# One transpose instead of two for each expert, the inner norm on ScalarE, and the next layer ahead of the third up product

## The chip, the cores and the metric

The kernel runs on one core of a Trainium2 chip. The metric is the device time of one execution in microseconds (us). Five engines work side by side, each on its own list of instructions in order, and meet at semaphores: PE (TensorE, matrix products), ACT (ScalarE), DVE (VectorE), POOL (GpSimd) and SP (SyncE, which issues the DMAs).

## The reference, cut to what matters

```python
x = x + _layernorm(_L0_attn_ref(_layernorm(x), ...))      # layer 1: gated attention, 4 batches of 1024 tokens
x = x + _layernorm(_L0_ffn_ref(_layernorm(x), ...))       # layer 2

def _L0_ffn_ref(x, ...):                                  # x is the normalised input, D = 256
    x_attn = _layernorm(x, ln_g, ln_b) @ attn_w + attn_b + x
    g = x_attn.reshape(2, 8, tpe, 256)                    # 8 experts, 512 tokens each
    h = gelu(g @ w1[e] + b1[e])                           # 256 -> 1024
    y = h @ w2[e] + b2[e]                                 # 1024 -> 256
    return gelu(y @ next_w + next_b)
```

All of it is fp32. The layer normalises twice: the outer norm gives x, the inner norm is taken of x again. Both subtract the same mean of a token and differ only in the factor that they multiply with, one number for each token.

## The kernel before, in words

An fp32 product is made of three products of rounded parts: a value is split into a high part (rounded to the 4-byte type `fp32r`) and a low part (the rest), and `product` (lines 56 to 61) does weights-low by data-high, weights-high by data-low, weights-high by data-high. So every operand needs a high part, made on ACT, and a low part, made on DVE or POOL from the value and the high part.

Layer 1 runs batch by batch (functions `stage1` and `stage2` on each engine) and stores its result, x2, in DRAM. It is the first 390 us and the change touches only the last `stage2`, in whose 16 steps n expert 0 is prepared. Layer 2 runs expert by expert, 0 to 7; experts 0 and 1 are written out, 2 to 6 are a loop (`Fori`), 7 is written out. The order of work is written by hand: each engine has its own function `expert` with a loop over f, the 8 blocks of 128 hidden features, and calls to small functions at certain f.

For expert e, in the order in which the data flows:

- SP loads 512 rows of x2 into `xf` (`load_x`), and the weights (`load_w1`, `load_w2`).
- DVE takes mean and variance (`xstats`), POOL makes the factors of the outer and the inner norm from them (`factors`, seven operations of 4 elements a partition, among them two powers).
- DVE makes `l5`, the inner norm (`inner`); ACT makes `x4`, the outer norm (`outer`). Tokens stand on partitions there.
- PE transposes both (`turn`, eight 128x128 transposes for `l5`, eight for `x4`), so that features stand on partitions. ACT reads the transposed `l5` twice, with gain and shift, as high part and as value (`turned`, four operations), and the transposed `x4` with the bias into `xa`. DVE takes the low part (`l5_low`).
- PE multiplies with the attention weights (`attn`, 12 products of 512 columns); DVE adds the result to `xa` (`xa_sum`); ACT and DVE split it (`xa_high`, `xa_low`).
- PE does `up` for f = 0 to 7 (6 products each); ACT applies gelu twice (`hidden`: high part and value) and DVE takes the low part (`h_low`). PE does `down` for f (6 products), the last two f by output half (`down_last`). ACT reads y twice (`y_evict`: high part and value), DVE takes the low part (`y_low`), and PE does the `next_layer` (24 products of 256 columns).
- DVE adds the bias (`next_bias`), ACT applies gelu (`gelu_out`), DVE takes statistics (`gstats`), POOL makes the factor, DVE normalises (`gnorm`), POOL adds the residual (line 642, 128x1024), SP stores.
- The weights are split in quarters ahead of their use: high parts on ACT (`w1_high`, `w2_high`), low parts of w1 on DVE (`w1_low`), of w2 on POOL (`w2_low`).

These overlap: while PE does the ups and downs of expert e, the other engines prepare expert e+1 and finish e-1. PE's order in an expert e from 1 to 6 is: up 0 (still in e-1), up 1, up 2, down 0, next layer of e-1, up 3, down 1, up 4, down 2, turn `l5` of e+1, up 5, down 3, up 6, down 4, turn `x4` of e+1, up 7, attn of e+1, down 5, the last downs, up 0 of e+1. Two PSUM banks take the results of `up` in turn, so up f waits until ACT has read up f-2:

```python
pe.wait_ge(h_staged, KF * e + max(f - 1, 0))
```

## Time and profile before

| | us |
|---|---|
| median of 3 runs | 641.96 |
| lowest and highest | 641.71, 642.32 |
| the profiled execution: its own time | 640.66 |
| its span, first to last instruction | 638.7 |
| PE busy | 617.3 (97% of the span) |
| DVE, ACT, POOL busy | 498.0, 402.9, 310.6 |
| granted clock of TensorE, mean | 0.997 of full speed |

The page gives busy time by engine; matmuls are pipelined and their ends are modelled, so the distance from one start to the next says what a product costs, not its duration. The profiled execution took 1.3 us less than the median. Its span is 2.0 us shorter than its own time.

### The profile page before, as it was taken

How to read it: one execution, taken by the hardware profiler on the slowest of the kernel's cores; microseconds unless marked ns; L12 is line 12 of the kernel's file. 1: busy time of each engine (PE TensorE's matmuls, PEld its weight loads, DVE VectorE, ACT ScalarE, POOL GpSimd, SP SyncE). 2: the span in 40 equal slices, each digit the busy share in tenths (PEclk: the TensorE clock that was granted, in tenths of full speed). 3: DMA queues.
4: the chain of work that ended last, by engine and by line, in shares of the span. 5: the costliest groups of instructions: out<-in, count | busy, mean ns of one | idle time of the engine just before them, and what ended most of it. 6: DMA issues, size and time to landing. Idle time of an engine off the chain costs nothing.

```text
span 638.7 us, 9929 instructions
## 1 busy us (share of the span) xinstructions
PE 617.3 (97%) x3068; PEld 516.3 (81%) x3068; DVE 498.0 (78%) x921; ACT 402.9 (63%) x698; POOL 310.6 (49%) x341
## 2 busy tenths in 40 slices
PE   8988999999999999999999999999999999999994
PEld 7766788878888878888878888888888888888783
DVE  6789957899967889867989778686777777776755
ACT  4684436674626682727583446688787888787853
POOL 5577403775404875214874003855555453536332
PEclk9999999999999999999999999999999999999998
DMA  7103001104002013001014013343334333434202
GB/s 263 57 1 100 0 1 34 34 1 131 2 1 66 2 34 99 0 0 66 0 56 142 1 55 128 111 122 131 103 128 144 118 131 104 152 122 148 66 1 99
DMA packets 39872, 47.18 MB, mean 74 GB/s; under 512 B 2080, under 2 KB 36640, under 8 KB 39840
## 3 DMA queue, kind: packets, MB, share of 16 engines
q1 hardware_dynamic: 39136, 45.85, 22.0%
q10 hardware_dynamic: 704, 0.93, 0.6%
q8 instruction: 16, 0.26, 0.2%
q14 instruction: 16, 0.13, 0.1%
HBM read 38.00 MB, written 8.78 MB: 73 GB/s over the span
## 4 chain that ended last, share of the span: by engine, by line
PE 75%; DVE 8%; ACT 7%; issue 5%; POOL 3%; DMA 1%; ACTq 0%; SPq 0%; DVEq 0%; POOLq 0%
PE A L59 16%; PE A L61 16%; PE A L60 16%; PE W L59 8%; PE W L61 8%; PE W L60 8%; PE W L1785 2%; ACT y_hi L976 2%; DMA xin<-in_x 1%; DVE kt L1242 1%; ACT h L966 1%; DVE kn_lo L1228 1%; ACT y L977 1%; PE W L1571 1%; ACT kn_hi L786 1%
## 5 line engine op out<-in xcount | busy, mean ns | idle before, releaser
L786 ACT ACTIVATE kn_hi<-kt 128x512 fp32r<-128x512 f32 x64 | 40.5, 632 | 110.4 <-DVE kt L1242 110.3
L59 PE MATMUL A<-kn_hi,v_lo 128*128 128x512 f32 x256 | 101.1, 395 | 3.7 <-DVE kn_lo L1228 3.6
L60 PE MATMUL A<-kn_lo,v_hi 128*128 128x512 f32 x256 | 99.8, 390 | 0.0
L61 PE MATMUL A<-kn_hi,v_hi 128*128 128x512 f32 x256 | 99.8, 390 | 0.0
L647 POOL TENSOR_TENSOR w_lo<-w_raw,w_hi 128x512 fp32r<-128x512 f32 x32 | 46.0, 1439 | 58.2 <-ACT w_hi L993 58.2
L1417 DVE TENSOR_TENSOR h_lo<-h,h_hi 128x512 fp32r<-128x512 f32 x64 | 51.7, 811 | 26.5 <-ACT h L966 26.4
L965 ACT ACTIVATE h_hi<-A,b1c 128x512 fp32r<-128x512 f32 x64 | 45.2, 706 | 34.3 <-PE A L61 34.3
L1228 DVE TENSOR_TENSOR kn_lo<-kt,kn_hi 128x512 fp32r<-128x512 f32 x64 | 51.6, 807 | 15.1 <-ACT kn_hi L786 12.4
L59 PEld LDWEIGHTS A<-kn_hi,v_lo 128*128 128x128 f32 x256 | 48.0, 188 | 18.6 <-DVE kn_lo L1228 6.9
L1237 DVE SCALAR_TENSOR_TENSOR kt<-W,bias 128x512 f32<-128x512 f32 x64 | 43.8, 684 | 22.2 <-PE W L61 22.1
L564 POOL TENSOR_TENSOR ave<-amv,eps 128x4 f32<-128x4 f32 x8 | 4.4, 545 | 107.8 <-DVE amv L1178 107.8
L61 PEld LDWEIGHTS A<-kn_hi,v_hi 128*128 128x128 f32 x256 | 48.1, 188 | 10.2
L60 PEld LDWEIGHTS A<-kn_lo,v_hi 128*128 128x128 f32 x256 | 48.1, 188 | 9.6
L59 PE MATMUL A<-xa_hi,w_lo 128*128 128x512 f32 x128 | 51.9, 406 | 2.1 <-ACT h L966 2.0
L1242 DVE SCALAR_TENSOR_TENSOR kt<-kt 128x512 f32<-128x512 f32 x64 | 51.9, 811 | 0.2
L59 PE MATMUL A<-h_hi,w_lo 128*128 128x512 f32 x128 | 49.9, 390 | 0.4 <-DVE h_lo L1417 0.4
L60 PE MATMUL A<-xa_lo,w_hi 128*128 128x512 f32 x128 | 50.0, 391 | 0.0
L61 PE MATMUL A<-xa_hi,w_hi 128*128 128x512 f32 x128 | 49.9, 390 | 0.0
L61 PE MATMUL A<-h_hi,w_hi 128*128 128x512 f32 x128 | 49.9, 390 | 0.0
L60 PE MATMUL A<-h_lo,w_hi 128*128 128x512 f32 x128 | 49.8, 389 | 0.0
L966 ACT ACTIVATE h<-A,b1c 128x512 f32<-128x512 f32 x64 | 45.3, 707 | 0.0
L642 POOL TENSOR_TENSOR xr<-xr,g 128x1024 f32<-128x1024 f32 x7 | 22.7, 3238 | 28.9 <-DVE g L1394 28.9
(229 smaller groups left out, 1785.6 us busy)
## 6 DMA issues: line engine op xcount, KB each, us to landing
w_raw<-in_w SPq DMA_DIRECT2D x16, 1024.0 KB, 5.3
xres<-in_x SPq DMA_DIRECT2D x8, 512.0 KB, 3.5
x_dram<-xres SPq DMA_DIRECT2D x8, 512.0 KB, 3.0
xf<-x_dram SPq DMA_DIRECT2D x16, 256.0 KB, 3.7
xr<-x_dram SPq DMA_DIRECT2D x16, 256.0 KB, 2.9
out<-xr SPq DMA_DIRECT2D x14, 256.0 KB, 2.3
xin<-in_x SPq DMA_DIRECT2D x3, 1024.0 KB, 5.7
xin<-in_x SPq DMA_DIRECT2D x2, 256.0 KB, 3.6
```

Of the source, the lines that this page charges most:

```text
L59: nc.tensor.matmul(out, w_lo, x_hi, start=start, stop=False)
L60: nc.tensor.matmul(out, w_hi, x_lo, start=False, stop=False)
L61: return nc.tensor.matmul(out, w_hi, x_hi, start=False, stop=stop)
L642: nc.gpsimd.tensor_tensor(xr[:, :, :], xr[:, :, :], g[:, :, :], ALU.add).then_inc(out_ready, 1)
L647: nc.gpsimd.tensor_tensor(w2_lo[:, ks, :], w2_raw[:, ks, :], w2_hi[:, ks, :].bitcast(f32), ALU.subtract).then_inc(w2_ready, 1)
L786: nc.scalar.activation(kn_hi[:, n % KR, :], kt[:, n % 2, :], ACT.Copy).then_inc(kn_hi_ready, 1)
L965: nc.scalar.activation(h_hi[:, f % HR, :], HB[f % 2][:, :], ACT.Gelu, bias=b)
L966: nc.scalar.activation(h32[:, f % 2, :], HB[f % 2][:, :], ACT.Gelu, bias=b).then_inc(h_staged, 1)
L1228: nc.vector.tensor_tensor(kn_lo[:, n % KR, :], kt[:, n % 2, :], kn_hi[:, n % KR, :].bitcast(f32), ALU.subtract).then_inc(kn_ready, 1)
L1237: nc.vector.scalar_tensor_tensor(kt[:, n % 2, :], W[n % 2][:, :], S ** -0.5, bias[:, c0:c0 + HALF], ALU.mult, ALU.add).then_inc(t_ready, 1)
L1242: nc.vector.scalar_tensor_tensor(kt[:, n % 2, :], kt[:, n % 2, :], 0.0, kt[:, n % 2, :], ALU.max, ALU.mult).then_inc(kn_staged, 1)
L1417: nc.vector.tensor_tensor(h_lo[:, f % HR, :], h32[:, f % 2, :], h_hi[:, f % HR, :].bitcast(f32), ALU.subtract).then_inc(h_ready, 1)
```

## The change

It makes only one transpose of each expert's rows. `l5` is (x - mean) times the inner factor, the outer norm is (x - mean) times the outer factor, so the transposed outer norm is the transposed `l5` times the ratio of the factors. That ratio is one number for each token, and tokens stand in the columns after the transpose: POOL computes it (`factors`, now nine operations), SP stores the 512 numbers in DRAM and loads them as one row into all partitions (`store_ratio`, `load_ratio`), one expert ahead, and DVE multiplies the transposed `l5` in PSUM with that row (`x4_turned`). `xstats` and `factors` therefore run two experts ahead. The bias of the attention product is added in `xa_sum`.

`inner` moves from DVE to ACT, to f = 2, and `outer` is gone. `turn` stands at f = 3. `y_evict` becomes `y_high`: ACT writes the high part alone, and DVE's `y_low` reads y from PSUM and adds the bias itself. The next layer stands ahead of up 2. `gnorm` moves from f = 5 to f = 6, and POOL's `result` comes behind `factors`. In expert 0, the statistics of the last attention rows move from `stage2` into f = 0. The core of the diff:

```diff
+        def turn_bank(e, k):
+            return M[k]
+        def attn_bank(e, d):
+            return M[d] if is_first(e) else M[KH + d]
...
+        def before(e, f):
+            return 0 if is_first(e) and f == 0 else KF * e + f - 1
...
+            def store_ratio(e):
+                wait_apart(sp, (x0_loaded, 16), (ratio_ready, e + 1), (ratio_loaded, 16 * e))
+                with nc.allow_non_contiguous_dma(reason="512 floats, one for each token"):
+                    sp.dma_start(ratios_v, ratio[:, :, 0]).then_inc(ratio_stored, 16)
+            def load_ratio(e):
+                wait_apart(sp, (x0_loaded, 16), (ratio_stored, 16 * (e + 1)), (x4T_ready, 2 * e))
+                sp.dma_start(ratio_row[:, :], ratios.partition_broadcast(P)).then_inc(ratio_loaded, 16)
...
+            with sp.Fori(2, NX - 2) as e:
+                load_x(e + 2)
                 load_w1(e + 1)
                 load_w2(e + 1)
+                store_ratio(e + 2)
                 store(e - 1)
+                load_residual(e)
+                load_ratio(e + 2)
...
+                pool.wait_ge(l5_ready, e)
+                pool.wait_ge(ratio_stored, 16 * e)
...
+                nc.gpsimd.tensor_tensor(e5[:, :, :], zero[:, 0:TH, :], xmv[:, :, 0:1], ALU.subtract
+                                        ).then_inc(eln_steps, 1)
...
-                nc.gpsimd.tensor_tensor(e4[:, :, :], e3[:, :, :], mhalf[:, 0:TH, :], ALU.pow).then_inc(e4_ready, 1)
+                pool.wait_ge(eln_steps, n + 4)
+                nc.gpsimd.tensor_tensor(e4[:, :, :], e3[:, :, :], mhalf[:, 0:TH, :], ALU.pow).then_inc(eln_steps, 1)
                 nc.gpsimd.tensor_tensor(e2[:, :, :], e1[:, :, :], mhalf[:, 0:TH, :], ALU.pow).then_inc(eln_steps, 1)
-                pool.wait_ge(eln_steps, n + 4)
-                nc.gpsimd.tensor_tensor(e5[:, :, :], xmv[:, :, 0:1], e2[:, :, :], ALU.mult).then_inc(eln_steps, 1)
-                pool.wait_ge(eln_steps, n + 5)
-                nc.gpsimd.tensor_tensor(e6[:, :, :], zero[:, 0:TH, :], e5[:, :, :], ALU.subtract
...
+                pool.wait_ge(eln_steps, n + 6)
+                nc.gpsimd.tensor_tensor(e6[:, :, :], e5[:, :, :], e4[:, :, :], ALU.mult).then_inc(e4_ready, 1)
+                nc.gpsimd.tensor_tensor(e7[:, :, :], e3[:, :, :], e4[:, :, :], ALU.mult).then_inc(eln_steps, 1)
+                pool.wait_ge(eln_steps, n + 7)
+                nc.gpsimd.tensor_tensor(ratio[:, :, :], e7[:, :, :], e2[:, :, :], ALU.mult).then_inc(ratio_ready, 1)
...
-                if not last:
-                    factors(e + 1)
                 if first:
                     rates(B - 1, 1)
                 w2_low(e, 3)
+                if not first:
+                    result_rate(e - 1)
+                if ahead:
+                    factors(e + 2)
...
+            def inner(e):
+                act.wait_ge(e4_ready, e + 1)
+                act.wait_ge(etr_done, 2 * e)
...
                 for t in range(TH):
-                    last = nc.scalar.activation(x4[:, t, :], xf[:, t, :], ACT.Identity, bias=e6[:, t, :],
-                                                scale=e2[:, t, :])
...
-                act.wait_ge(etr_done, 4 * e + m + 1)
-                if m >= KH:
-                    act.wait_ge(xa_ready, 2 * e)
-                    nc.scalar.activation(xa[:, k, :], bank(e, m)[:, :], ACT.Identity,
-                                         bias=col[:, C_AB + k:C_AB + k + 1]).then_inc(x4T_ready, 1)
...
-                act.wait_ge(h_ready, KF * e + max(f - 1, 0))
+                act.wait_ge(h_ready, before(e, f))
...
-            def y_evict(e, d):
...
-                nc.scalar.activation(y32[:, d, :], Y[d][:, :], ACT.Identity, bias=b).then_inc(y_staged, 1)
+                nc.scalar.activation(y_hi[:, d, :], Y[d][:, :], ACT.Identity, bias=b2c[:, bass.ds(e * KH + d, 1)]
+                                     ).then_inc(y_staged, 1)
...
+                        if not first:
+                            w1_high(e, 2)
...
+                        if not first:
                             w1_high(e, 3)
-                        w2_high(e, 2)
+                        w2_high(e, 3)
+                        if not last:
+                            inner(e + 1)
...
                     if f == 3 and not first:
                         gelu_out(e - 1)
...
-                    if f == 4:
-                        outer(e + 1)
-                    if f == 5:
+                    if f == 3 and not last:
                         turned(e + 1, 0)
                         turned(e + 1, 1)
+                    if f == 6 and not last:
                         w1_high(e + 1, 0)
-                    if f == 6:
-                        turned(e + 1, 2)
...
-            def inner(e):
...
-                    last = nc.vector.tensor_scalar(l5[:, t, :], xf[:, t, :], xmv[:, t, 0:1], e4[:, t, :],
-                                                   ALU.subtract, ALU.mult)
...
+            def x4_turned(e, k):
+                dve.wait_ge(l5_staged, 2 * e + k + 1)
+                dve.wait_ge(ratio_loaded, 16 * (e + 1))
+                nc.vector.tensor_tensor(xa[:, k, :], turn_bank(e, k)[:, :], ratio_row[:, :], ALU.mult
+                                        ).then_inc(x4T_ready, 1)
...
-                nc.vector.tensor_tensor(xa[:, d, :], M[d][:, :], xa[:, d, :], ALU.add).then_inc(xa_staged, 1)
+                nc.vector.scalar_tensor_tensor(xa[:, d, :], attn_bank(e, d)[:, :], col[:, C_AB + d:C_AB + d + 1],
+                                               xa[:, d, :], ALU.add, ALU.add).then_inc(xa_staged, 1)
...
-                nc.vector.tensor_tensor(y_lo[:, d, :], y32[:, d, :], y_hi[:, d, :].bitcast(f32),
-                                        ALU.subtract).then_inc(y_ready, 1)
+                nc.vector.scalar_tensor_tensor(y_lo[:, d, :], Y[d][:, :], b2c[:, bass.ds(e * KH + d, 1)],
+                                               y_hi[:, d, :].bitcast(f32), ALU.add, ALU.subtract
+                                               ).then_inc(y_ready, 1)
...
-                    if f == 0 and not last:
-                        xstats(e + 1)
...
+                    if f == 2 and not first:
+                        w1_low(e, 3)
+                        dve.wait_ge(out_ready, e - 1)
+                        next_bias(e - 1, 0)
+                        next_bias(e - 1, 1)
...
-                    if f == 4 and not first:
+                    if f == 3 and not first:
                         gstats(e - 1)
-                    if f == 5 and not last:
-                        l5_low(e + 1)
-                    if f == 5 and not first:
+                    if f == 3 and not last:
+                        l5_low(e + 1, 0)
+                        l5_low(e + 1, 1)
+                        x4_turned(e + 1, 0)
+                        x4_turned(e + 1, 1)
+                    if f == 5 and ahead:
+                        xstats(e + 2)
+                    if f == 6 and not first:
                         gnorm(e - 1)
-                    if last:
-                        continue
-                    if f == 2:
-                        inner(e + 1)
-                    if f == 6:
+                    if f == 6 and not last:
                         w1_low(e + 1, 0)
...
-                pe.wait_ge(h_staged, KF * e + max(f - 1, 0))
+                pe.wait_ge(h_staged, before(e, f))
...
-                    pe.wait_ge(y_staged, 2 * e)
+                    pe.wait_ge(y_ready, 2 * e)
...
                 for f in range(KF):
+                    if f == 2 and not first:
+                        next_layer(e - 1)
                     if f:
                         up(e, f)
...
                     if f >= 2:
                         down(e, f - 2)
-                    if f == 2 and not first:
-                        pe.wait_ge(x4T_ready, 2 * (e + 1))
-                        next_layer(e - 1)
-                    if last:
-                        continue
-                    if f == 4:
-                        pe.wait_ge(xa_staged, 2 * (e + 1))
+                    if f == 3 and not last:
...
                         turn(e + 1, 0)
                         turn(e + 1, 1)
-                    if f == 6:
-                        pe.wait_ge(g_biased, 2 * e)
-                        turn(e + 1, 2)
-                        turn(e + 1, 3)
```

On ACT, in an expert of the loop, around the inner norm (`x_56` and `l_56` are `x4` and `l5`, `h_74` is the value of the hidden block, `l_hi` and `l5T` the transposed parts, `w_hi` the weights' high parts). Before:

```order
L965 ACTIVATE h_hi<-A,b1c 128x512
L966 ACTIVATE h_74<-A,b1c 128x512
L993 ACTIVATE w_hi<-w_raw 128x512
L965 ACTIVATE h_hi<-A,b1c 128x512
L966 ACTIVATE h_74<-A,b1c 128x512
L982 ACTIVATE g<-g 128x512 x2
L965 ACTIVATE h_hi<-A,b1c 128x512
L966 ACTIVATE h_74<-A,b1c 128x512
L934 ACTIVATE x_56<-xf,e 128x256 x4
L965 ACTIVATE h_hi<-A,b1c 128x512
L966 ACTIVATE h_74<-A,b1c 128x512
L950 ACTIVATE l_hi<-W,col 128x512
```

Of the change:

```order
L1003 ACTIVATE h_hi<-A,b1c 128x512
L1004 ACTIVATE h_74<-A,b1c 128x512
L1025 ACTIVATE w_hi<-w_raw 128x2x256
L1030 ACTIVATE w_hi<-w_raw 128x512
L974 ACTIVATE l_56<-xf,e 128x256 x4
L1003 ACTIVATE h_hi<-A,b1c 128x512
L1004 ACTIVATE h_74<-A,b1c 128x512
L1019 ACTIVATE g<-g 128x512 x2
L988 ACTIVATE l_hi<-W,col 128x512
L989 ACTIVATE l5T<-W,col 128x512
```

Each piece begins with the hidden block of f = 2. Between it and that of f = 3 there was one weight copy; now there are two and the four operations of the norm.

On POOL, in expert 1 (`e` are the factors, `xr` the rows of the residual and the result). Before:

```order
L619 TENSOR_TENSOR e<-xmv,eps 128x4
L621 TENSOR_TENSOR e<-e,eps 128x4
L623 TENSOR_TENSOR e<-e,xmv 128x4
L625 TENSOR_TENSOR e<-e,mhalf 128x4
L626 TENSOR_TENSOR e<-e,mhalf 128x4
L628 TENSOR_TENSOR e<-xmv,e 128x4
L630 TENSOR_TENSOR e<-zero,e 128x4
L647 TENSOR_TENSOR w_lo<-w_raw,w_hi 128x512
L637 TENSOR_TENSOR g<-gmv,eps 128x4
L639 TENSOR_TENSOR g<-g,mhalf 128x4
L642 TENSOR_TENSOR xr<-xr,g 128x1024
```

Of the change:

```order
L678 TENSOR_TENSOR g<-g,mhalf 128x4
L656 TENSOR_TENSOR e<-xmv,eps 128x4
L657 TENSOR_TENSOR e<-zero,xmv 128x4
L660 TENSOR_TENSOR e<-e,eps 128x4
L662 TENSOR_TENSOR e<-e,xmv 128x4
L664 TENSOR_TENSOR e<-e,mhalf 128x4
L665 TENSOR_TENSOR e<-e,mhalf 128x4
L667 TENSOR_TENSOR e<-e 128x4
L668 TENSOR_TENSOR e<-e 128x4
L670 TENSOR_TENSOR ratio<-e 128x4
L683 TENSOR_TENSOR xr<-xr,g 128x1024
```

The factors stood ahead of a weight part and of the rate of the result; now all nine stand right ahead of the large addition.

## Rows read from the trace of the kernel before

**Rows 1.** The page: busy time by engine, and the landing time of weight loads.

```profile
PE 617.3 (97%) x3068; PEld 516.3 (81%) x3068; DVE 498.0 (78%) x921; ACT 402.9 (63%) x698; POOL 310.6 (49%) x341
...
w_raw<-in_w SPq DMA_DIRECT2D x16, 1024.0 KB, 5.3
```

**Rows 2.** Timeline of PE, expert 3: start us, duration us, engine, line, operation.

```profile
485.06 0.50 PE L59 MATMUL A<-xa_hi,w_lo 128*128 128x512 f32 x1 [0.28 <-ACT h L966]
...
487.93 0.28 PE L59 MATMUL W<-nw_hi,y_lo 128*128 128x256 f32 x1
...
490.81 0.40 PE L59 MATMUL A<-xa_hi,w_lo 128*128 128x512 f32 x1
...
502.38 0.39 PE L61 MATMUL A<-h_hi,w_hi 128*128 128x512 f32 x1
502.61 1.03 PE L1785 MATMUL W<-ident,x 128*128 128x128 f32 x8
...
503.72 0.40 PE L60 MATMUL A<-xa_lo,w_hi 128*128 128x512 f32 x1
...
514.15 0.39 PE L61 MATMUL A<-xa_hi,w_hi 128*128 128x512 f32 x1
514.82 0.50 PE L59 MATMUL A<-xa_hi,w_lo 128*128 128x512 f32 x1 [0.28 <-ACT h L966]
```

**Rows 3.** Timeline of ACT, the same expert.

```profile
492.48 0.69 ACT L965 ACTIVATE h_hi<-A,b1c 128x512 fp32r<-128x512 f32 x1 [2.56 <-PE A L61]
...
493.64 1.15 ACT L982 ACTIVATE g<-g 128x512 f32<-128x512 f32 x2
...
496.36 2.07 ACT L934 ACTIVATE x<-xf,e 128x256 f32<-128x256 f32 x4
...
499.98 0.78 ACT L950 ACTIVATE l_hi<-W,col 128x512 fp32r<-128x512 f32 x1
...
502.63 0.66 ACT L988 ACTIVATE w_hi<-w_raw 128x512 fp32r<-128x512 f32 x1
```

**Rows 4.** Timeline of PE, expert 0.

```profile
399.76 0.39 PE L59 MATMUL A<-h_hi,w_lo 128*128 128x512 f32 x1
...
407.03 1.06 PE L1785 MATMUL W<-ident,l 128*128 128x128 f32 x8 [0.29 <-DVE l L1386]
```

**Rows 5.** Timeline of POOL, expert 0.

```profile
394.83 2.55 POOL L647 TENSOR_TENSOR w_lo<-w_raw,w_hi 128x512 fp32r<-128x512 f32 x2 [9.23 <-ACT w_hi L993]
```

**Rows 6.** Timeline of POOL, end of expert 2.

```profile
475.19 3.30 POOL L642 TENSOR_TENSOR xr<-xr,g 128x1024 f32<-128x1024 f32 x1 [4.58 <-DVE g L1394]
478.46 1.75 POOL L647 TENSOR_TENSOR w_lo<-w_raw,w_hi 128x512 fp32r<-128x512 f32 x1
```

**Rows 7.** Timeline of DVE, the same stretch.

```profile
475.54 0.69 DVE L1444 TENSOR_TENSOR w_lo<-w_raw,w_hi 128x512 fp32r<-128x512 f32 x1
...
477.34 1.70 DVE L1417 TENSOR_TENSOR h_lo<-h,h_hi 128x512 fp32r<-128x512 f32 x1
```

**Rows 8.** Timeline of POOL, expert 3: five of the seven factor operations.

```profile
489.58 0.64 POOL L619 TENSOR_TENSOR e<-xmv,eps 128x4 f32<-128x4 f32 x1
...
491.50 1.34 POOL L625 TENSOR_TENSOR e<-e,mhalf 128x4 f32<-128x4 f32 x1
492.82 1.03 POOL L626 TENSOR_TENSOR e<-e,mhalf 128x4 f32<-128x4 f32 x1
493.93 0.26 POOL L628 TENSOR_TENSOR e<-xmv,e 128x4 f32<-128x4 f32 x1
494.27 0.85 POOL L630 TENSOR_TENSOR e<-zero,e 128x4 f32<-128x4 f32 x1
```

**Rows 9.** Timeline of DVE, expert 7.

```profile
619.79 1.38 DVE L1394 TENSOR_SCALAR g<-g,gmv 128x256 f32<-128x256 f32 x4 [0.91 <-POOL g L639]
...
623.62 0.96 DVE L1417 TENSOR_TENSOR h_lo<-h,h_hi 128x512 fp32r<-128x512 f32 x1 [1.85 <-ACT h L966]
```

**Rows 10.** Timeline of PE, expert 7.

```profile
624.73 0.47 PE L59 MATMUL A<-h_hi,w_lo 128*128 128x512 f32 x1 [0.40 <-DVE h_lo L1417]
```

More of the change, by code:

```diff
@@ L425, in _ @@
                 sp.dma_start(nb_row[:, r, :], nbias.partition_broadcast(P)).then_inc(nb_loaded, 16)
+            load_x(1)
+            store_ratio(0)
+            load_ratio(0)
             sp.wait_ge(qk_done, 16 * B)
@@ L428, in _ @@
             sp.dma_start(nw_raw[:, :, :], nw.rearrange("(k p) n -> p k n", p=P)).then_inc(nw_loaded, 16)
-            load_x(1)
+            store_ratio(1)
             load_w1(1)
+            load_ratio(1)
+            load_x(2)
             store_half(0)
@@ L648, in w2_low, with expert @@
                                         ALU.subtract).then_inc(w2_ready, 1)
-            def expert(e, first, last):
+            def expert(e, first, last, ahead):
                 if first:
@@ L993, in w2_high, with expert @@
                 nc.scalar.activation(w2_hi[:, ks, :], w2_raw[:, ks, :], ACT.Copy).then_inc(w2_hi_ready, 1)
-            def expert(e, first, last):
+            def expert(e, first, last, ahead):
                 for f in range(KF):
@@ L1352, in stage2 @@
                             xa_low(0)
-                    if n == (13 if ahead else 14):
+                    if n == 13 and ahead:
                         astats(b, 0)
@@ L1445, in w1_low, with expert @@
                                         ALU.subtract).then_inc(w1_ready, 1)
-            def expert(e, first, last):
+            def expert(e, first, last, ahead):
                 for f in range(KF):
@@ L1850, in next_layer, with expert @@
                     last.then_inc(next_done, 1)
-            def expert(e, first, last):
+            def expert(e, first, last, ahead):
                 if first:
```

240 lines of the change are left out of this document (113 added, 127 removed).

## The prediction

> **What bounds the kernel now.** I read the page first: PE is busy for 97% of the span, the next engine for 78% [rows 1]. So only two things can shorten the kernel: less work on PE, or fewer of its stops. Next the timeline of PE in one expert [rows 2]. A product of 512 columns starts 0.23 us after the one before it, six of them (an up or a down) are 1.36, the 24 of the next layer run from 487.93 to 490.81, which is 2.88. Eight transposes start at 502.61, and the second product behind them starts at 503.72, 1.11 later instead of 0.23: a group of eight costs 0.88. And at 514.15 the expert's only stop stands: the first product of up 2 starts 0.67 behind the last of up 1, where 0.23 is the pace, so 0.44 is wait, for ACT's second gelu of block 0. That first product also takes 0.50 instead of 0.39, so I price the stop at 0.55. From up 2 of expert 3 (485.06) to up 2 of expert 4 (514.82) a period is 29.76. Everything between is PE at its pace: 108 products of 512 columns, 24 of 256, two groups of transposes, one stop.
>
> The last question is who will be late when PE gets faster. For that I need ACT [rows 3], and DVE against POOL [rows 6 to 8].
>
> **A clock for the new expert.** I count from the start of up 0 and put PE's new order on it: up 0 at 0, up 1 at 1.36, next layer at 2.72, up 2 at 5.60, down 0 at 6.96, up 3 at 8.32, down 1 at 9.68, transposes due at 11.04. ACT starts a hidden block 1.67 after up starts (490.81 to 492.48 [rows 2, 3]), is free 1.16 later (to 493.64), and the second gelu ends 1.28 after the first began.
>
> *The stop before up 2* goes. Block 0 is ready at about 2.95, and up 2 comes at 5.60. The next layer, which now comes first, needs y's low part. ACT reads y's second half at 0.3, done at 1.0 with one operation where there were two, DVE then takes some 0.7, what its operations of 512 columns take in these rows [rows 7] (the new form reads PSUM and adds a bias, which no row here shows in this place; 0.6 to 1.0 leaves the term alone): 1.7, or 2.3 if a weight part on DVE is late, against 2.72. Seven experts (1 to 7), 0.55 each: **-3.8**.
>
> *Transposes.* One group of eight less for each of the eight experts, all on PE's path: 8 x 0.88 = **-7.0**.
>
> *Expert 0's stop*: its transposes waited for DVE's inner norm, itself behind POOL's factors; at 407.03 PE had sat 0.29 behind a modelled end, which itself lies 0.16 behind the next start at full pace (0.39 - 0.23), so 0.45 [rows 4]. The factors of expert 1 are now made in the last `stage2`: **-0.45**.
>
> *A new stop before the transposes.* ACT's order after block 2 is [block, two weight copies, four norm operations]. Block 2 starts at 5.60 + 1.67 = 7.27, ACT is free at 8.43, a weight copy from SBUF costs like a gelu from SBUF, of which two take 1.15 together [rows 3], so I count 0.52 for each, and the norm starts at 9.47. Four such operations on the same shapes take 2.07 (`outer` at 496.36 [rows 3]), so `l5` is there at 11.55 and PE, which is due at 11.04, loses 0.53. Six experts (1 to 6): **+3.2**. Behind it ACT does block 3, the two gelus, and the four reads of the transposed rows (499.98 to 502.63, 2.65): 11.45 + 1.16 + 1.05 + 2.65 = 16.3, then block 4, staged at 17.6. Up 6 needs that at 17.9. DVE's chain there, statistics, two low parts, two products with the ratio row, is done at about 18.9 with the low part of block 4; down 4 is due at 19.3. Both hold with 0.3, so I put nothing there.
>
> *DVE against POOL.* At 475.19 POOL was to start the addition, but DVE's weight part ran to 476.23; the addition ended at 478.49, 2.26 later. DVE's `h_low`, which needs 0.6, was issued at 477.34 inside it and ended at 479.04: it had to wait for POOL. POOL's next weight part, from 478.46, ended 1.17 after that, at 480.21 [rows 6, 7]. They exclude each other when both read two SBUF tensors. Small ones too: POOL's e at 489.58 took 0.64, at 493.93 only 0.26 [rows 8]. So it matters when POOL's addition, now behind nine factor operations, meets DVE's `xa_low`, on which up 0 waits. DVE's new `xstats` at f = 5 ends at 21.4. Seven operations took 489.58 to 495.12, 5.5 us [rows 8]. Without waits a power takes 1.03 (492.82) and the others 0.3 with their gap, so nine take between 4.2 and 7.1. I take 6: while they run, DVE has as many two-tensor operations as before. The addition then starts at 27.4. DVE's two `xa_low` are at 25.7 and 26.4 and end at 27.1, up 0 is due at 28.8: no loss. It holds DVE's weight part until 29.7, `y_low` ends at 31.0, the next layer is due at 31.5: no loss either. Expert 6 has no factors, so there the addition starts at 23.9, delays a `h_low` and lets a weight part in between the `xa_low`: **+0.5** (0 to 1).
>
> *Expert 0*: the statistics of the last attention rows and their rates come ahead of the first w2 parts on POOL (394.83 before [rows 5]). They may end at the due time of down 0 (399.76 before, 0.88 earlier now [rows 4]): **+0.2** (0 to 0.8).
>
> *The tail.* In expert 7 `gnorm` came ahead of the low part of block 6, at 619.79; now it comes behind it and ends about 1.6 later, at 622.8. The addition then holds DVE until 625.1; `h_low` of block 7, issued at 623.62, ended at 624.58 and will end at 625.75 [rows 9], and PE, which resumed at 624.73 [rows 10], stands 1.2 longer, on the path to the end. One ACT operation less ahead of the last `y_low` gives 0.15 back: **+1.05** (0 to 1.2).
>
> *Taken at nothing.* The ratio's store and load have about ten us between `factors` and their use. SP waits longer at `store_ratio`, with only the store of the result and the next residual behind it. The w1 load, now behind `load_x`, which waits for the norm, goes out near 12.6 and lands 5.3 later [rows 1]; ACT wants it at 20.7. Without that 3 us of cover a late load would delay block 7 one for one. In `stage2`, DVE's added work in n = 12 and 13 ends before PE's attn of expert 0.
>
> **Sum**: -3.8 - 7.0 - 0.45 + 3.2 + 0.5 + 0.2 + 1.05 = -6.3. Against the profiled execution (640.66) that is 634.4; against the median, which is 1.3 higher, 635.7. A period would be 29.76 - 0.88 - 0.55 + 0.53 = 28.86.
>
> **The rivals.** (A) *ACT is not late*: the norm is there when PE arrives and the tail's collision stays out. Then 641.96 - 6.3 - 3.2 - 1.05 = 631.4. For it speaks that 0.53 is a small difference of long sums (11.55 against 11.04), and that a later next layer or a slower up on PE would close it; against it, that every part of ACT's sum is a duration of the same form in the same stage, in order on one engine.
>
> (B) *One more small stop each expert*, at up 6, down 4 or before up 0 (the addition slips between the two `xa_low`: it would hold the second to 29.3, 0.5 late). 0.5 x 5 = 2.5: 638.2. The margins of 0.3 speak for it.
>
> (C) *The addition comes first*: the factors take 4.2, not 6, and the addition starts at 25.6, right ahead of the first `xa_low`. Held until 27.9, that ends at 28.5; POOL's weight part goes next, to 29.6; the second ends at 30.3. Up 0 is 1.5 late plus 0.1 of slow start, in six experts, 9.6 instead of the 0.5 above: -6.3 - 0.5 + 9.6 = +2.8, 644.8. It decides where `xstats` plus factors end before 25.7. The Trainium skill, SBUF — State Buffer, section "SBUF: two separate sides", gives the pair of ports to whichever starts first, for the whole instruction; by that rule this is what happens as soon as the addition starts first. The one overlap here [rows 6, 7] agrees.
>
> (D) *Nothing comes of it*, as PE waits elsewhere for what it no longer does: within 1 us of 641.96. Against it stands that PE's only stop in an expert has one cause.
>
> **Chances.** A 0.13, forecast 0.55 (634 to 637.4), B 0.17, C 0.09, D 0.06. Range: A's 0.13 reaches down to 631.4; I set 632.0, and up 640.5, which takes in B and leaves out C, D and the lower edge of A. A measurement tells 0.2% (1.3 us) from no change. Faster: the forecast, A and B, 0.86. Same: D and a part of C, 0.07. Slower: most of C, 0.07.
>
> **What would show it.** Right: L1785's transposes x64 instead of x128 on PE; a period near 28.9; no wait of PE before up 2, and a wait for ACT's norm before each group of transposes, near 0.3 to 0.5; POOL's 1024-column addition starting after the second `xa_low`; the last `h_low` ending near 1 us behind ACT. Wrong: PE waiting for DVE's `xa_lo` at up 0 (C or B), for `h_lo` at down 4, for `y_lo` at the next layer, or no wait for the norm (A).

## The result and the profile after

The changed kernel takes 635.27 us (median of 4 runs, 634.77 to 636.34) where the kernel before takes 641.84 (640.94 to 642.32): a ratio of 0.9911 with a 95% interval of 0.9899 to 0.9924, so 6.6 us faster. Run once more, later, it took 637.16 beside 640.96 for the kernel before, so 3.8 us faster (`again`, below). Its profiled execution took 634.79, with a span of 633.0 (638.7 before).

The page of the kernel after: busy time by engine, then three DMA issues (KB each, median us to landing). They answer to [rows 1]; the result's store landed in 2.3 us before, and the ratio's row is new.

```profile
PE 609.9 (96%) x3004; PEld 509.7 (81%) x3004; DVE 493.1 (78%) x905; ACT 386.2 (61%) x664; POOL 309.2 (49%) x357
...
w_raw<-in_w SPq DMA_DIRECT2D x16, 1024.0 KB, 8.0
...
out<-xr SPq DMA_DIRECT2D x14, 256.0 KB, 8.4
...
ratio_row<-ratios SPq DMA_DIRECT2D x8, 256.0 KB, 4.9
```

The page of the kernel before has for the result's store:

```profile
out<-xr SPq DMA_DIRECT2D x14, 256.0 KB, 2.3
```

PE is 7.4 us less busy, and it still bounds the kernel. But look at the stores: 8.4 us for a quarter of a megabyte. The prediction had put the ratio's transfers at nothing.

Timeline of PE, experts 3 and 4, against [rows 2]: start us, duration us, engine, line, operation.

```profile
489.57 0.39 PE L61 MATMUL A<-h_hi,w_hi 128*128 128x512 f32 x1
490.33 1.09 PE L1811 MATMUL W<-ident,l 128*128 128x128 f32 x8 [0.37 <-ACT l L974]
491.18 0.48 PE L59 MATMUL A<-xa_hi,w_lo 128*128 128x512 f32 x1
...
519.21 0.55 PE L1811 MATMUL W<-ident,l 128*128 128x128 f32 x3 [0.37 <-ACT l L974]
```

One group of eight transposes is left (the last row counts three of its eight, as the window shown ends inside the group). The stop before up 2 is gone. A new one stands ahead of the transposes, 0.76 from the last product's start where the pace is 0.23: 0.53. From 490.33 to 519.21 a period is 28.88; the prediction said 28.86. ACT shows the stop's cause in the same stretch, against [rows 3]: the norm (`inner`) starts behind two weight copies, and ends when PE goes on.

```profile
487.17 0.63 ACT L1025 ACTIVATE w_hi<-w_raw 128x512 fp32r<-128x512 f32 x1
487.69 0.63 ACT L1030 ACTIVATE w_hi<-w_raw 128x512 fp32r<-128x512 f32 x1
488.21 2.07 ACT L974 ACTIVATE l<-xf,e 128x256 f32<-128x256 f32 x4
```

POOL in expert 3, against [rows 6, 8], first and last factor operation, then the addition:

```profile
500.30 0.40 POOL L656 TENSOR_TENSOR e<-xmv,eps 128x4 f32<-128x4 f32 x1 [4.18 <-DVE xmv L1412]
...
505.45 0.56 POOL L670 TENSOR_TENSOR ratio<-e 128x4 f32<-128x4 f32 x1
505.97 2.39 POOL L683 TENSOR_TENSOR xr<-xr,g 128x1024 f32<-128x1024 f32 x1
508.32 1.74 POOL L688 TENSOR_TENSOR w_lo<-w_raw,w_hi 128x512 fp32r<-128x512 f32 x1
```

And DVE's two `xa_low` there:

```profile
504.49 1.47 DVE L1444 TENSOR_TENSOR xa_lo<-xa,xa_hi 128x512 fp32r<-128x512 f32 x2
```

They end at 505.96, and the addition starts at 505.97. The nine factor operations took 5.7 us. The last of them started 0.96 behind `xa_low`, and a part of that is being held by it: this is the whole distance to rival C, in which the addition comes first.

The tail, against [rows 9, 10]: DVE, POOL and PE of expert 7.

```profile
614.62 1.38 DVE L1419 TENSOR_SCALAR g<-g,gmv 128x256 f32<-128x256 f32 x4
616.73 2.27 DVE L1449 TENSOR_TENSOR h_lo<-h,h_hi 128x512 fp32r<-128x512 f32 x1 [0.73 <-ACT h L1004]
```

```profile
616.08 2.37 POOL L683 TENSOR_TENSOR xr<-xr,g 128x1024 f32<-128x1024 f32 x1 [5.58 <-DVE g L1419]
```

```profile
617.04 0.39 PE L61 MATMUL A<-h_hi,w_hi 128*128 128x512 f32 x1
619.14 0.47 PE L59 MATMUL A<-h_hi,w_lo 128*128 128x512 f32 x1 [1.71 <-DVE h_lo L1449]
```

`gnorm` comes behind block 6, the addition starts ahead of the last `h_low`, and PE stands 2.10 - 0.23 = 1.87 (0.57 before).

Last, SyncE's DMA issues from expert 2 to 3. Before, the residual was issued 3.1 us after the result's store:

```profile
478.52 0.92 SPq L405 DMA_DIRECT2D out<-xr  x2
481.63 1.08 SPq L400 DMA_DIRECT2D xr<-x_dram  x2
```

After:

```profile
477.19 0.37 SPq L403 DMA_DIRECT2D ratios<-ratio  x1
479.65 0.97 SPq L425 DMA_DIRECT2D out<-xr  x2
488.79 0.97 SPq L420 DMA_DIRECT2D xr<-x_dram  x2
489.96 0.34 SPq L407 DMA_DIRECT2D ratio_row<-ratios  x1
...
492.05 0.37 SPq L411 DMA_DIRECT2D w_raw<-in_w  x1
```

Now it is 9.1 us, and the row's load stands behind it. It goes out 0.37 us before the expert's transposes. Between the end of the factors (477.13) and DVE's first product with the row (495.78) are 18.6 us: 2.5 pass until the result's store goes out, 9.1 until the residual, 1.2 until the row's load and 4.8 until it has landed. So 1.0 is left, and 0.55 to 0.85 in experts 2, 4 and 5, of the ten that I had counted. In expert 6 the row landed 0.59 after DVE wanted it. I call that a late row below.

### The profile page after: what moved, and what is told of

Read it like the earlier page. It is cut to its first block, busy times and chain, and to the rows that moved or that the text cites. A ratio compares the mean times of both kernels' runs of the same rounds, so it can differ in the third digit from the quotient of the medians.

```text
span 633.0 us, 9662 instructions
## 1 busy us (share of the span) xinstructions
PE 609.9 (96%) x3004; PEld 509.7 (81%) x3004; DVE 493.1 (78%) x905; ACT 386.2 (61%) x664; POOL 309.2 (49%) x357
## 4 chain that ended last, share of the span: by engine, by line
PE 76%; DVE 7%; ACT 7%; issue 3%; DMA 3%; POOL 3%; SPq 0%; ACTq 0%; POOLq 0%; DVEq 0%
PE A L59 15%; PE A L61 15%; PE A L60 15%; PE W L59 10%; PE W L61 10%; PE W L60 10%; DVE kt L1274 1%; DMA out<-xr 1%; DVE kn_lo L1260 1%; ACT l L974 1%; ACT h L1004 1%; PE W L1811 1%; DMA ratio_row<-ratios 1%; PE W L1606 1%; DMA xin<-in_x 1%
## 5 line engine op out<-in xcount | busy, mean ns | idle before, releaser
L1449 DVE TENSOR_TENSOR h_lo<-h,h_hi 128x512 fp32r<-128x512 f32 x64 | 48.1, 760 | 45.3 <-ACT h L1004 40.4
L1260 DVE TENSOR_TENSOR kn_lo<-kt,kn_hi 128x512 fp32r<-128x512 f32 x64 | 51.7, 807 | 14.8 <-ACT kn_hi L830 12.1
L59 PE MATMUL A<-xa_hi,w_lo 128*128 128x512 f32 x128 | 50.6, 396 | 0.1
L59 PE MATMUL W<-ow_hi,o_lo 128*128 128x256 f32 x128 | 36.0, 281 | 0.0
```

Source lines behind the costliest of these rows:

```text
L59: nc.tensor.matmul(out, w_lo, x_hi, start=start, stop=False)
L1260: nc.vector.tensor_tensor(kn_lo[:, n % KR, :], kt[:, n % 2, :], kn_hi[:, n % KR, :].bitcast(f32), ALU.subtract).then_inc(kn_ready, 1)
L1449: nc.vector.tensor_tensor(h_lo[:, f % HR, :], h32[:, f % 2, :], h_hi[:, f % HR, :].bitcast(f32), ALU.subtract).then_inc(h_ready, 1)
```

## The experiments

Twelve kernels ran. "Before" was 640.77 to 640.96 beside them.

| kernel | us, median (range) | ratio to before, 95% |
|---|---|---|
| order_alone | 637.6 (636.8 to 638.9) | 0.9954 (0.9941 to 0.9966) |
| next_back | 641.2 (639.6 to 642.2) | 1.0002 (0.9993 to 1.0011) |
| copies_early | 637.5 (636.4 to 638.7) | 0.9942 (0.9929 to 0.9955) |
| add_first | 659.7 (657.0 to 661.7) | 1.0289 (1.0266 to 1.0311) |
| norm_on_dve | 647.9 (643.2 to 649.5) | 1.0084 (1.0056 to 1.0111) |
| turn_twice | 647.7 (646.4 to 649.6) | 1.0097 (1.0082 to 1.0111) |
| tail | 643.6 (638.3 to 646.5) | 1.0041 (1.0021 to 1.0061) |
| copies_tail | 642.1 (638.2 to 644.9) | 1.0015 (0.9997 to 1.0033) |
| again | 637.2 (635.9 to 639.4) | 0.9948 (0.9932 to 0.9963) |
| pieces | 638.3 (637.7 to 638.7) | 0.9962 (0.9949 to 0.9974) |
| fix_both | 630.4 (630.3 to 630.6) | 0.9837 (0.9824 to 0.9850) |
| fix_place | 630.8 (629.3 to 631.1) | 0.9835 (0.9820 to 0.9850) |

**order_alone**: the kernel before, with only the next layer moved ahead of up 2.

```diff
 for f in range(KF):
+    if f == 2 and not first:
+        pe.wait_ge(x4T_ready, 2 * (e + 1))
+        next_layer(e - 1)
     if f:
         up(e, f)
```

> The kernel before with one edit: the next layer ahead of the third up product. My account: the stop of 0.55 ahead of up 2 goes seven times (-3.8), and y's low part, made from four ACT operations here, comes just when PE wants it, so up to 0.1 is lost each time: 638.0 to 638.8. Rival (the stop only moves, to the wait for y's low part): PE waits for DVE y_lo ahead of the next layer by 0.3 or more, 640 to 641.8.

It gave 3.3 us of the 3.8 that the stop before up 2 was priced at. The spans of the two traces, counted from up 0 of expert 0, also differ by 3.3. So this part works without the rest of the change.

**next_back**: the changed kernel with the next layer behind down 0 again.

```diff
-    if f == 2 and not first:
-        next_layer(e - 1)
     if f:
         up(e, f)
     if f >= 2:
         down(e, f - 2)
+    if f == 2 and not first:
+        next_layer(e - 1)
```

> The changed kernel with one edit: the next layer back behind down 0. My account: a stop of 0.2 to 0.35 comes back ahead of up 2 (block 0 is ready at 2.95, up 2 due at 2.72) in seven experts, +1.4 to +2.4, but block 2 starts 2.9 earlier, so the norm is there when PE wants to transpose and the 0.5 stop goes in six experts, -3.0: 633.7 to 634.7, a little below the changed kernel's 635.3. Rival (the order was worth its 3.8 in this kernel too): 639.

My account failed here. The stop before up 2 came back (0.24 to 0.39 in seven experts) and the one ahead of the transposes went, as expected. But PE now waited for `xa_low` at up 0 in three experts, and in expert 6 for a `h_low` behind a row that was 3.0 late (the other `h_low` is the tail's). PE's waits from expert 0 on, in us in total, times, longest:

```profile
PE A L59 <- DVE xa_lo L1444: 3.8, 3, 1.4
PE A L59 <- DVE h_lo L1449: 3.4, 2, 1.7
```

**copies_early**: ACT's fourth weight copies behind block 1, so that the norm isn't late. It should remove the +3.2.

```diff
 if f == 1:
     if not first:
         w1_high(e, 2)
     w2_high(e, 2)
+    if not first:
+        w1_high(e, 3)
+        w2_high(e, 3)
 if f == 2:
-    if not first:
-        w1_high(e, 3)
-    w2_high(e, 3)
+    if first:
+        w2_high(e, 3)
```

> The changed kernel with one edit: ACT makes the fourth weight copies behind block 1, in its idle 1.5 us, and not between block 2 and the norm. My account: the norm starts 1.04 earlier, the stop ahead of the transposes goes in six experts, and block 4 is 1.0 earlier, so none comes at up 6: 632.3. Rival (ACT's sum is the bound, the stop moves to up 6 or down 4): 634.5 to 635.3.

The stop ahead of the transposes went in every expert, and the kernel was no faster: 637.5, where the changed kernel had 635.3 and, in `again`, 637.2. DVE and POOL at the end of expert 4:

```profile
537.04 3.64 DVE L1446 TENSOR_TENSOR xa_lo<-xa,xa_hi 128x512 fp32r<-128x512 f32 x2
```

```profile
537.17 0.61 POOL L670 TENSOR_TENSOR ratio<-e 128x4 f32<-128x4 f32 x1
537.73 2.40 POOL L683 TENSOR_TENSOR xr<-xr,g 128x1024 f32<-128x1024 f32 x1
```

The addition got in between the two `xa_low` (3.64 instead of 1.47), and up 0 was 0.55 to 0.75 late, in three of six experts; in one more it was 1.35 late, and there a late row had cost PE 2.17 before. The reason: `xa_low` hangs on PE's products, the factors on ACT's reads and DVE's statistics. Count from the start of the transposes. `xa_low` starts at 14.1 with the stop and without it. POOL's last factor operation, where `xa_low` doesn't hold it, starts at 14.8 with the stop (in `again`, below) and at 13.7 to 14.2 without it (here and in copies_tail). The first factor operation tells the same, 10.0 with the stop and 9.5 without: ACT then isn't behind, and DVE's statistics come earlier. PE's stop was what kept POOL behind DVE.

**add_first**: POOL's addition ahead of the factors.

```diff
-if ahead:
-    factors(e + 2)
-if first:
-    finish(B - 1, 1)
-else:
-    result(e - 1)
+if first:
+    if ahead:
+        factors(e + 2)
+    finish(B - 1, 1)
+else:
+    result(e - 1)
+    if ahead:
+        factors(e + 2)
```

> The changed kernel with one edit: POOL does the large addition of a result ahead of the nine factor operations. My account (POOL's addition and DVE's two-tensor operations exclude each other): as in expert 6, the addition starts behind gnorm and holds h_low of block 7, and PE stops 0.5 at the last downs, now in six experts instead of one: +2.4, 637.7, with h_low taking some 2 us. Rival (they do not exclude each other, expert 6's stop has another cause): 635.3 and h_low 0.7.

22 us above what I gave it, and the collision is not why. SyncE and DVE around expert 4:

```profile
485.47 0.37 SPq L403 DMA_DIRECT2D ratios<-ratio  x1
486.04 0.97 SPq L425 DMA_DIRECT2D out<-xr  x2
498.11 0.97 SPq L420 DMA_DIRECT2D xr<-x_dram  x2
499.27 0.34 SPq L407 DMA_DIRECT2D ratio_row<-ratios  x1
```

```profile
504.05 1.29 DVE L1434 TENSOR_TENSOR xa<-W,ratio_row 128x512 f32<-128x512 f32 x2 [3.03 <-DMA ratio_row<-ratios]
```

The result's store, now right behind the ratio's, took 12 us; the row came late in five experts (17.6 us of DVE's waits), and each late row makes the next factors late. The ratio's way round, factors, store, row, product with it, statistics, factors, had become the bound: 33.0 to 34.4 us from one late product with the row to the next, and 33.4 to 34.0 from one expert's transposes to the next in three cases (31.7 in the last). The stop of 0.5 at the last downs, which I had expected, came in none of the six experts.

**norm_on_dve**: the four norm operations on DVE, behind block 2's `h_low`, ACT's gone.

```diff
 h_low(e, f)
+if f == 2 and not last:
+    inner(e + 1)
```

> The changed kernel with the inner norm back on DVE, behind the low part of block 2. My account: ACT's four operations were what PE waited for ahead of the transposes, in six experts, 0.5 each; DVE has l5 ready at 10.6 of the expert's clock, PE is due at 11.04: -3.0, 632.3. Rival (another thing holds the transposes, or DVE is now late with the chain of f = 3): 634.5 to 636.5, with a wait of PE for DVE l or h_lo.

The edit itself was no cure: on DVE the four took 2.32 to 2.35 and ended no sooner, so PE's stop ahead of the transposes stayed (0.43 to 0.53), expert 0 got one of 2.60, and late rows gave three stops of 1.35 to 1.69. One of 3.49 stood ahead of a group of transposes in expert 4. Its source is on ACT: the first gelu of block 2 starts 4.68 after up 2 starts instead of 1.68, so 3.0 late, and the profile shows nothing that ACT waited for in that time.

**turn_twice**: every transpose done twice, to price them.

```diff
-for t in range(TH):
+for t in list(range(TH)) * 2:
```

> The changed kernel with every transpose done twice into the same place. My account: PE's own work is the bound, so eight groups of eight cost what the removed ones saved, 0.79 to 0.88 each: +6.3 to +7.0, 641.6 to 642.3. Rival (transposes were covered by waits for other engines): under +3, below 638.5.

The price is right. Timeline of PE:

```profile
496.46 1.97 PE L1811 MATMUL W<-ident,l 128*128 128x128 f32 x16 [0.37 <-ACT l L974]
498.18 0.48 PE L59 MATMUL A<-xa_hi,w_lo 128*128 128x512 f32 x1
```

Sixteen take 1.72 to the next product, eight took 0.85: 0.87 for a group, 7.0 for eight. But the span grew by 14.8 against the changed kernel's, not by 7.0 (this execution was the slowest of four; the medians are 10.5 above `again` and 12.4 above the first runs). PE comes 0.87 later to everything behind the transposes, so `xa_low` starts 15.0 after their start, and the factors nearly keep their place (the last at 14.6): the addition came first, up 0 was 0.75 to 1.53 late in five experts, 6.6 together, and one group of transposes came 1.4 later than the others, for the same reason as in norm_on_dve: ACT's first gelu of block 2 was 1.4 late on nothing shown.

**tail** and **copies_tail**: in the last expert, `gnorm` ahead of block 6's `h_low` as it was before; the second with copies_early's edit as well.

```diff
+if f == 6 and last:
+    gnorm(e - 1)
 h_low(e, f)
...
-if f == 6 and not first:
+if f == 6 and not first and not last:
     gnorm(e - 1)
```

> The changed kernel with gnorm ahead of the low part of block 6 in expert 7 alone, as it stood before. My account: the addition on POOL starts earlier and is over when block 7 comes, and the stop at the last downs shrinks from 1.87 to about 0.6: -1.2, 634.1. Rival (the end hangs on the last result's chain anyway): 635.3.

> The changed kernel with the two edits, early weight copies and gnorm earlier in expert 7. My account: both gains are on PE's path and add up, -3.0 and -1.2: 631.1. Rival: one takes the other's place, 632.3 or above.

In the tail, the edit did what it should: the stop of 1.87 became 0.29 and 0.28. But the medians are 9.5 and 11.0 above my account. In the experts before, which the first edit doesn't touch, there are late rows (0.3 to 2.4 in four experts of `tail`), late weights, and the addition coming first behind these. A kernel that lost time where it hadn't been edited made me doubt every comparison against the changed kernel's four runs, so I ran it again.

**again**: the changed kernel as it is.

> The changed kernel unchanged, beside the edits of it, since every edit so far came out 2 to 24 us above what my account gave. Two things are in their traces. (1) The load of the ratio row: the ratio's store is 512 pieces of 4 bytes, the store of the result behind it lands after about 8 us where it took 2.3 before, SyncE waits for that ahead of the residual and the ratio's load, and DVE's first operation with the row waits for it (0.3 to 5.4 us) wherever the load goes out later than about 0.2 us before the expert's transposes. In the changed kernel's own trace it goes out 0.37 to 0.57 before them. (2) POOL's addition starts ahead of xa_low wherever the factors end earlier against it, and up 0 is 0.7 to 1.5 late; in the changed kernel's trace the addition starts in the 0.02 us after xa_low. If these two margins are the whole story, this kernel is on them by a hair: 635 to 638, with some of its runs longer by 1 to 3 us. If the edits' losses have another cause that is in each of them alone, 634.8 to 636.3 as before and no DVE wait for the row outside expert 6.

637.16 with a spread of 3.4, 1.9 above its first median: it is on the edge itself. Its trace has a chain that shows how the two margins hang together, ACT, DVE and POOL at the end of expert 2:

```profile
475.38 0.63 ACT L1030 ACTIVATE w_hi<-w_raw 128x512 fp32r<-128x512 f32 x1 [1.76 <-DMA w_raw<-in_w]
475.92 1.14 ACT L995 ACTIVATE xa_hi<-xa 128x512 fp32r<-128x512 f32 x2
```

```profile
476.57 3.48 DVE L1444 TENSOR_TENSOR xa_lo<-xa,xa_hi 128x512 fp32r<-128x512 f32 x2 [0.77 <-ACT xa_hi L995]
```

```profile
476.57 2.93 POOL L683 TENSOR_TENSOR xr<-xr,g 128x1024 f32<-128x1024 f32 x1
```

The weights land late, ACT's copy waits for them with `xa_high` queued behind it, `xa_low` is late, and the addition is there at the same moment: up 0 came 1.44 late. Two rows were late as well (0.2 and 0.7), and the second cost PE 0.5.

**pieces**: the ratio is stored in 128 pieces of 16 bytes instead of 512 of 4.

```diff
-ratios_v = ratios.rearrange("(t p) -> p t", p=P)
+ratios_v = ratios.rearrange("(p t) -> p t", t=TH)
...
-nc.vector.tensor_tensor(xa[:, k, :], turn_bank(e, k)[:, :], ratio_row[:, :], ALU.mult
+nc.vector.tensor_tensor(xa[:, k, :].rearrange("q (t p) -> q t p", t=TH),
+                        turn_bank(e, k)[:, :].rearrange("q (t p) -> q t p", t=TH),
+                        ratio_row[:, :].rearrange("q (p t) -> q t p", t=TH), ALU.mult
```

> The ratio stored in 128 pieces of 16 bytes (partition by partition) in place of 512 of 4, and DVE reading the row with a stride. If the small pieces are what holds the queue: the result's store lands in about 2.5 us instead of 8.4, the ratio's load goes out some 5 us earlier against the transposes, the weights land in about 5.5 us instead of 8, DVE never waits for the row, and the time is that of the changed kernel less its wait in expert 6, 0.4 to 0.5: 634.8 where that has 635.3, and it spreads less. If the bytes of the row's load (256 KB for each expert) or the order on SyncE are what holds it, the store of the result still lands after 7 us or more and the time stays as it is. If DVE's strided read costs more (above 0.9 us for one instead of 0.69), up 0 comes later by twice that excess and the time grows by up to 2 us.

The expectation came true in two points, that the small pieces hold the queue and that the strided read costs time, and failed in two: the weights still land late, and the time is 638.3 instead of 634.8. Two stretches while the stores run (length, busy us of PE, PEld, DVE, ACT, POOL with their instructions, granted clock, DMA share, GB/s), first of the changed kernel, then of this one:

```profile
481.00:484.00 3.00, 3.00 (x25) 2.91 (x24) 1.18 (x2) 3.00 (x7) 1.47 (x2) 1.00 1.73 91
484.00:488.00 4.00, 4.00 (x22) 3.35 (x21) 1.53 (x4) 2.51 (x6) 1.39 (x1) 1.00 0.43 27
```

```profile
481.00:484.00 3.00, 3.00 (x21) 2.73 (x20) 1.48 (x3) 2.42 (x5) 1.84 (x2) 1.00 0.53 175
484.00:488.00 4.00, 4.00 (x25) 3.55 (x25) 1.34 (x2) 2.51 (x5) 2.14 (x2) 1.00 0.57 193
```

With small pieces the DMA engines are busy (1.73; a packet's whole time is counted where it starts, so the share can pass 1) and move little (91, then 27 GB/s). The trace's records of single packets show which ones take the time. The 4-byte pieces themselves are nearly all through in 0.35 us, at some 7 ns each. The 1 KB packets of the result's store behind them are slow: between 440 and 600 us, 147 packets of 1 KB or more took over 1 us each, where 0.046 is the median; here it is six, and in the kernel before 12. With larger pieces the result's store lands in 2.3 instead of 8.4, the row's load goes out 6.4 us before the transposes instead of 0.4, and no row is late. But DVE's two products with the strided row cost more:

```profile
496.81 2.03 DVE L1432 TENSOR_TENSOR xa<-W,ratio_row 128x512 f32<-128x512 f32 x2
```

2.03 instead of 1.28, which makes `h_low`, and not up 0, late by 0.45 to 0.48 in six experts: 2.8 us on PE. So no gain, but the spread fell from 3.4 to 1.1. The weights' landing (7.5 against 8.0) hardly moved: that number came from `w1` and `w2` being issued 0.5 us apart (before, 4.9 us apart, they landed in 5.3), and my expectation of 5.5 was wrong.

**fix_both**: pieces, copies_tail, and a wait that fixes the addition's place.

```diff
 else:
+    if not last:
+        pool.wait_ge(xa_ready, 2 * (e + 2))
     result(e - 1)
```

> Four edits together: the small pieces as 128, POOL's addition waiting for xa_low, ACT's weight copies behind block 1, and gnorm ahead of block 6 in the last expert. The last two cost 6 to 8 us more than my account gave (642.1 in place of 631.1). If late rows and the addition's place are all that stood against them, the account holds now: 635.3 - 3.2 (no stop before the transposes) - 1.6 (tail) - 0.9 (both stops of expert 6) = 629.6, 629 to 631, and no stop of PE above 0.3 between the first expert and the last next layer. If only the late row was the cause, the same. If something else in these edits slows PE, as a lower clock not brought on by a stop, or weights late in themselves, 635 or above.

630.37, spread 0.35. That is 4.9 below the changed kernel's first runs, 6.8 below `again`, and 10.6 below before. From expert 1 to the tail PE has no stop of 0.25 or more left. Its one wait in the experts' stretch is the last layer's, at the very end:

```profile
PE W L59 <- DVE y_lo L1569: 1.3, 1, 1.3
```

**fix_place**: the same without `pieces`.

> The kernel at 630.37 with the ratio again in 512 pieces of 4 bytes and read without a stride: POOL's addition waits for xa_low, ACT's copies behind block 1, gnorm early in the last expert. It divides what cured the edits (642.1 to 630.4) between the addition's place and the late row. If the place was all of it: 629.9 to 630.6, at the cured kernel or 0.3 below it, as DVE's products with the row are 1.28 instead of 2.04 for two. If the row counts too: from the first product with the row to the addition are 10.2 us (in the changed kernel's trace), from there to the next load of the row 12.8, to its landing 4.8 to 5.6, a round of 27.8 to 28.6, against the 28.4 that PE needs for an expert without stops; so DVE waits for the row in some experts by a few tenths up to 2, but up 0 never waits for xa_low behind an addition: 631 to 635, with a spread of 2 us or more where the cured kernel had 0.35. If neither, 637 and above with no such wait.

630.84, ratio 0.9835 against 0.9837, which lies between my two forecasts: the addition's place was nearly all of it. This kernel is copies_tail with one wait more. That one's trace has four stops for `xa_low`, 5.7 us together, and this one's has none. PE in copies_tail (in total, times, longest):

```profile
PE A L59 <- DVE xa_lo L1446: 5.7, 4, 2.6
```
 The late row is still here in two experts and costs PE one stop of 1.22, and the spread is 1.8. DVE's waits for the row:

```profile
DVE xa L1436 <- DMA ratio_row<-ratios: 2.8, 2, 2.0
```

The two cost about the same at the end: one pays DVE for the stride, the other a stop now and then. The wait alone, in the changed kernel as it is, did not run.

## Why the prediction was right, and where it wasn't

It said 635.7 and 634 to 637.4 for its own case; 635.27 and 637.16 are both inside. In gains over the kernel before, beside which each ran, the account of 6.3 fits the first (6.6) and not the second (3.8): the trace of `again` has stops of 1.43 and 0.52 that the first one lacks. Both come from what the prediction put at nothing. That its number held so well in the first four runs is in part luck. Term by term, in the profiled execution:

- *The stop before up 2*, -3.8: gone in all seven experts; alone it gave 3.3, so the term was 0.5 too large.
- *Transposes*, -7.0: 0.87 for a group, 6.1 for the seven from expert 0 on. In this one execution the group that fell away in the last `stage2` gave 0.1 of its 0.9: PE came to up 0 of expert 0 at 389.56 instead of 389.67. Part of the difference is a new wait for `kn_lo` there (354.57 to 354.97, about 0.2), the rest I could not place. Nor does any other trace show this group's gain: order_alone, with the old `stage2`, comes there at 389.17, and the kernels with the new one at 389.09 to 390.03. From expert 0 on, the spans differ by 5.6, and the terms without that group sum to 5.4.
- *Expert 0's stop*, -0.45: gone. *Its rates and first parts*, +0.2: no stop.
- *The new stop ahead of the transposes*, +3.2: 0.44, four times 0.53, 0.43, together 3.0. The clock for the new expert gave it to 0.01 us in the four.
- *Expert 6*, +0.5: 0.48 on PE, but by another way. There the row was 0.59 late, and `h_low` behind it; in `again` it wasn't, the addition started before `xa_low` as predicted, and no stop followed. Right by luck.
- *The tail*, +1.05: 1.87 - 0.57 - 0.10 = 1.2, by the mechanism named.
- *Taken at nothing: the ratio's store and load.* This is the step that failed, though the first four runs hide it. It put "only the store of the result and the next residual" behind the ratio's store, and not the row's own load, which stands behind both. "About ten us" forgot the wait that SyncE already had on the result's store, which the page of before put at 2.3 us, and assumed that 2 KB are cheap. In 512 pieces they make the store behind them land 6 us later, and the row is left with 0.55 to 1.0 us. Late rows stand in the traces of `again` and of seven of its edits, and are the main cause in the one that is 18.8 us slower than before (add_first).
- *Taken at nothing: the weights.* "Lands 5.3 later" was 7.6 (8.0 in the median). On the clock for the new expert `w1` went out at 13.3 and landed at 20.9, where ACT wants it at 20.7. ACT waited for weights three times in the first trace, 0.65 at most, and seven times in `again`, up to 1.8.
- *Taken at nothing: up 6.* The working takes 11.45 for the end of the norm and 1.05 for two gelus, where its own rows give 11.55 and 1.15. That is 0.2 of a margin of 0.3; no stop came at up 6.
- *Rival A*, 631.4, was wrong as a mechanism. It said what comes if ACT is not late; copies_early shows that then the addition comes first, so A turns into a milder C. In the runs here the +3.2 was had back only together with a fixed place for the addition.
- *Rival C*'s collision is real: one of the two holds the other to its end (3.5 to 4.4 us for two `xa_low` instead of 1.47). By the Trainium skill, SBUF — State Buffer, section "SBUF: two separate sides", the pair of ports is held for the whole instruction; the traces agree, as in none of the fourteen do the addition and such an operation of DVE both keep their own pace. Which goes next at a change is less plain than "whichever starts first": in the kernel before, the addition, whose record starts at 475.19 inside an `h_low`, is held by that one (to 475.63) and by a weight part recorded from 475.54 [rows 6, 7]; in `again`, held by the first `xa_low`, it goes ahead of the second. I gave C 0.09 on how long nine factors take, 4.2 or 6. They took 5.7, and the last started 0.96 behind `xa_low`; and next_back, copies_early, turn_twice and copies_tail, which move one side against the other by half a microsecond to one, all fell into it.

## What to carry to other kernels

A stop that a forecast prices as pure cost can be what keeps two other engines in order: before removing it, ask who arrives earlier then, and against whom. Where two engines exclude each other and one of them feeds the bound, fix their order by a wait instead of leaving it to half a microsecond; here that one wait took the same edits from 642.1 us (copies_tail) to 630.8 (fix_place). And before pricing a small DMA by its bytes, count its pieces and ask what queues behind it; here 2 KB cost the store behind them 6 us.

## What the hardware showed that I had not expected

*Small pieces.* Behind 512 pieces of 4 bytes a store of 256 KB landed after 8.4 us (median) instead of 2.3; behind 128 pieces of 16 bytes it took 2.3. The Trainium skill, DMA: Bandwidth & Descriptors, section "Why small descriptors are slow (HBM only)", has a fixed cost for each packet. The traces agree that many small packets are bad, but such a cost does not account for it: the pieces took some 7 ns each, and 143 to 214 packets of 1 KB or more took over 1 us in each of the ten traces with the 512 pieces, against 5 to 12 in the four others. Why the packets behind are slow stays open.

*A strided operand.* DVE's product of PSUM with a row from SBUF took 1.28 for two when the row was read in order, and 2.03 when its elements lay 16 bytes apart.

*Engines that stood for nothing.* In all ten traces with the 512 pieces DVE, ACT or POOL sat 0.4 to 3.6 us at a time in "issue" (waiting for nothing that the profile shows) between 400 and 600 us, in the stretch ahead of an expert's transposes; in the four without (before, order_alone, pieces, fix_both) none did. DVE's and ACT's waits of the changed kernel there:

```profile
DVE h_lo L1449 <- issue: 4.9, 2, 2.5
```

```profile
ACT h_hi L1003 <- issue: 1.5, 1, 1.5
```

Instructions delayed behind the small pieces would fit, but nothing here shows it: between 480 and 575 us no trace records a packet that fetches instructions, and some of these waits lie there. Waits of the same kind can stand under another name: in `tail` ACT's first gelu of block 2 in expert 4 came 1.1 late, with PE named as the releaser though its product was long done, and the stop ahead of the transposes was 1.66 instead of 0.53. The two stops in norm_on_dve and turn_twice above are of this kind.

*The clock.* After some long stops PE ran at half the pace for a while. In copies_early PE stood 2.17 up to 499.17, and from 500 on its granted clock was 0.50, the lower level of 1.2 GHz (columns as above):

```profile
500.00:503.00 3.00, 3.00 (x8) 2.30 (x7) 2.90 (x12) 1.12 (x2) 1.19 (x4) 0.50 0.72 232
```

Products went out 0.43 apart instead of 0.23, which added 1.4 us. A stop of 2.73 in `tail` was followed by nothing of the kind, while one of 2.73 in copies_tail was. Of the eleven stops above 2 us in all the traces, eight had the granted clock at 0.50 at their end or within 1 us of it; what decides it stays open.
